# Score tiles moved into the edge between attention units, stacks split at column 256, row normalisations on ScalarE with their stores on SyncE

**Trace summary.** How to read it: one execution, slowest core, us unless ns; L and a number is a source line. 1 busy time by engine, 2 the same in 40 slices (tenths; PEclk the granted TensorE clock), 3 DMA queues, 4 the chain that set the end, 5 groups by cost and what they waited for, 6 DMA issues and landing times. The chain is left out here.

```text
span 2618.0 us, 66109 instructions
## 1 busy us (share of the span) xinstructions
PE 2390.5 (91%) x12293; PEld 1811.4 (69%) x12294; DVE 1320.6 (50%) x3649; ACT 1513.7 (58%) x3761; POOL 1323.3 (51%) x1292
## 2 busy tenths in 40 slices
PE   0699999999999689998999989994999999999998
PEld 0588888888888455565655656552788888888886
DVE  8655555555533444545445454452555555555432
ACT  5666666666655335445454454542666666666654
POOL 3256555555555215344453444544465555556554
PEclk9899999999999789999999999986999999999999
DMA  8677777777720234333333333331687777878500
GB/s 303 206 191 172 187 177 176 182 182 194 178 32 0 75 97 103 97 102 90 97 101 91 104 94 97 90 98 67 158 193 192 171 172 181 191 176 195 115 0 0
DMA packets 180757, 348.81 MB, mean 133 GB/s; under 512 B 46695, under 2 KB 97767, under 8 KB 179538
## 3 DMA queue, kind: packets, MB, share of 16 engines
q0 software_dynamic: 75968, 148.61, 26.8%
q1 hardware_dynamic: 93456, 189.91, 24.8%
q10 hardware_dynamic: 11266, 9.61, 1.3%
HBM read 227.68 MB, written 117.44 MB: 132 GB/s over the span
## 5 line engine op out<-in xcount | busy, mean ns | idle before, releaser
L564 PE MATMUL f_psg<-f_wh,f_xh 128*128 x1272 | 531.2, 418 | 5.4 <-DVE f_idle L725 5.3
L564 PE MATMUL f_psg<-f_wh,f_xl 128*128 x1272 | 501.0, 394 | 0.0
L564 PE MATMUL f_psg<-f_wl,f_xh 128*128 x1272 | 498.2, 392 | 0.0
L507 POOL DMA_INDIRECT f_xg<-xn_rows,f_it x318 | 353.3, 1111 | 176.0 <-issue 71.1
L515 POOL DMA_INDIRECT x_rows<-f_ob,f_it x159 | 252.9, 1591 | 259.8 <-ACT f_ob L661 122.3
L515 POOL DMA_INDIRECT out<-f_ob,f_it x159 | 253.9, 1597 | 256.7 <-ACT f_ob L661 120.3
L1420 DVE CUSTOM_DVE_ANT_0 a_psa<-a_psa,cst 128x384 f32<-128x384 f32 (+3 forms) x512 | 247.6, 504 | 248.5 <-PE a_psa L1127 238.6
L661 ACT ACTIVATE f_ob<-f_pso,f_wcol 128x512 f32<-128x512 f32 x318 | 219.4, 690 | 190.8 <-PE f_pso L578 190.5
L1291 ACT ACTIVATE a_pt<-a_psb 128x256 f32<-128x256 f32 (+3 forms) x512 | 213.7, 438 | 198.5 <-PE a_psb L1190 193.3
L1025 POOL TENSOR_TENSOR a_pt<-a_pt 128x256 f32<-128x256 f32 (+2 forms) x384 | 267.0, 732 | 100.4 <-PE a_psc L1155 95.1
L732 DVE TENSOR_TENSOR f_xl<-f_psx,f_xh 128x512 fp32r<-128x512 f32 x318 | 220.0, 692 | 130.8 <-ACT f_xh L642 130.8
(11 more groups left out here) (198 smaller groups left out, 4335.4 us busy)
## 6 DMA issues: line engine op xcount, KB each, us to landing
f_wraw<-w_in SPq DMA_DIRECT2D x128, 768.0 KB, 5.8
a_stq<-a_qk SPq DMA_DIRECT2D x128, 144.0 KB
a_stk<-a_qk SPq DMA_DIRECT2D x128, 144.0 KB
r_xt<-x_in SPq DMA_DIRECT2D x8, 1024.0 KB, 14.3
xn_rows<-r_xt SPq DMA_DIRECT2D x8, 1024.0 KB, 16.6
a_xt<-x_rows SPq DMA_DIRECT2D x8, 1024.0 KB, 5.3
a_x<-x_rows SPq DMA_DIRECT2D x8, 1024.0 KB, 5.6
out<-a_x POOLq DMA_DIRECT2D x8, 1024.0 KB, 4.9
```

The lines of the kernel that those rows point to most:

```text
L507: g.indirect_dma_start(xg[:, n % XB, :], None, xn_d, bass.IndirectOffsetOnAxis(it[:, n:n + 1], 0), bounds_check=tok_max, oob_is_err=False) ...
L564: mm = pe.matmul(psg[:, j, :], x[:, j, k, :], w[:, cols], start=(k == 0 and n == 0), stop=(k == DC - 1 and n == 2))
```

**Old kernel.**

- median of three runs: 2617.32 us (2615.89 to 2617.87)
- the profiled execution, its own time: 2619.76 us
- its span in the profile: 2618.0 us
- mean granted TensorE clock: 0.962
- TensorE (PE) busy: 2390.5 us, 91%
- ScalarE (ACT) busy: 1513.7 us, 58%
- VectorE (DVE) busy: 1320.6 us, 50%
- GpSimd (POOL) busy: 1323.3 us, 51%

**Task.**

```python
x = x + 0.5 * ffn(layernorm(x), ...)      # 4096 rows of 512, 32 experts, 4 per row
# attention: 8 batches, 512 positions, 16 heads of 32
q, k, v = split(layernorm(x) @ Wqkv.T + b_qkv)
scores = einsum('bqhd,bkhd->bhqk', q, k) * scale + alibi_bias[None, :, None, :]
p = softmax(where(causal, scores, -1e9))
x = x + (einsum('bhqk,bkhd->bqhd', p, v).reshape(B, S, D) @ Wout.T + b_out)
x = x + 0.5 * ffn(layernorm(x), ...)
```

**Modification.** Score tiles 0 and 1 (first unit of a batch) or 0 to 5 (other units) are issued between the pieces of the q projection in the edge, and the last context product and the sums of the unit before stand inside that edge as well. The maxima are transposed after tile 13. The stacks are copied in halves of 256 columns; the key bias comes from a copy in HBM with one transfer a half. The row of high parts of the maxima is stored by ScalarE, that of low parts by SyncE. Both row normalisations go from VectorE (subtract, multiply) to ScalarE (scale and bias, for which GpSimd computes minus mean times inverse deviation), and the stores of the normalised rows go from GpSimd to SyncE. ScalarE's function table is loaded by hand, once per stage. SyncE and ScalarE have the first batch written out ahead of their loop.

```diff
-    LATE = S - P
-    A_AT = {0: (0, 1), 1: (2, 3), 2: (4, 5), 3: (6,), 4: (7,), 5: (8,), 6: (9,), 7: (10,), 8: (11,), 9: (12,),
-            10: (13,), 11: (14,), 12: (15,)}
+    LATE = S // 2
+    EDGE = {0: {3: (0, 1)}, 1: {0: (0, 1), 1: (2, 3), 2: (4,), 3: (5,)}}
+    A_AT = {0: {0: (2, 3), 1: (4, 5), 2: (6, 7), 3: (8,), 4: (9,), 5: (10,), 6: (11,), 8: (12,), 9: (13,), 10: (14,),
+                11: (15,)},
+            1: {0: (6,), 1: (7,), 3: (8,), 4: (9,), 5: (10,), 6: (11,), 8: (12,), 9: (13,), 10: (14,), 11: (15,)}}
...
-    STATS_AT = {5: (0,), 7: (1,), 9: (2,), 12: (3, TB)}
-    DONE_AT = {3: 0, 4: 1, 6: 2, 8: 3}
-    ROW_AT, LOW_AT = {5: 0, 6: 1, 8: 2, 9: 3}, {12: 0, 13: 1, 14: 2, 15: 3}
+    STATS_AT = {1: (0,), 3: (1,), 5: (2,), 6: (3,), 8: (TB,)}
+    DONE_AT = {3: 0, 4: 1, 6: 2, 9: 3}
+    ROW_AT, LOW_AT = {1: 0, 3: 1, 6: 2, 10: 3}, {13: 0, 14: 1, 15: 2}
...
# SyncE, stacks()
-                    for done, cols, told in ((12, slice(0, LATE), s_stk), (16, slice(LATE, S), s_stl)):
+                    for done, cols, told in ((8, slice(0, LATE), s_stk), (16, slice(LATE, S), s_stl)):
...
-                        for r in range(2):
-                            sp.dma_start(raw(stk[3 * HD + r:3 * HD + r + 1, slot:slot + HG, cols]),
-                                         raw(bias_r[g4 * HG:(g4 + 1) * HG, r, cols])).then_inc(told, 16)
+                        sp.dma_start(raw(stk[3 * HD:3 * HD + 2, slot:slot + HG, cols]),
+                                     d["bhl"][g4 * HG:(g4 + 1) * HG, :, cols].rearrange("h r n -> r h n")
+                                     ).then_inc(told, 16)
+                        if maxima_too and done == 8:
+                            maxima_low(u - 1, (g4 + 1) % 2)
...
# TensorE, scores_row()
-                        if t == TB - 1 and i % HG == 0:
+                        if t == TB // 2 and i % HG == 0:
                             pe.wait_ge(s_stl, u * STK + STK)
...
# TensorE, the edge
-                        project(out, (g + 2) % NG, 0, (0,))
-                    if g:
-                        sums(bk, u - 1, g - 1)
-                    if p_on:
-                        project(out, (g + 2) % NG, 0, range(1, DC)).then_inc(s_w, 1)
+                    for k in range(DC):
+                        if p_on:
+                            mm = project(out, (g + 2) % NG, 0, (k,))
+                        if p_on and k == DC - 1:
+                            mm.then_inc(s_w, 1)
+                        if a_on and k in EDGE[g > 0]:
+                            scores_row(u + 1, (g + 1) % 2, *EDGE[g > 0][k])
+                        if g and k == 1:
+                            context(u - 1, g - 1, TB - 1)
+                            sums(bk, u - 1, g - 1)
...
-                            if a_on and n == (15 if x_on else 14):
+                            if a_on and n == 13:
                                 turn_maxima(bk, u + 1, g, (g + 1) % 2)
-                    context(u, g, TB - 1)
...
# ScalarE, the normalisations that VectorE did before
+                def normed(out, src, which, t):
+                    return a.activation(out, src, ACT.Identity, bias=rstd[:, which, 2, t:t + 1],
+                                        scale=rstd[:, which, 0, t:t + 1])
...
+                a.preload_act_table_set("natural_log_exp_and_others")
...
# SyncE, the stores of the rows that GpSimd issued before
+                def rows_out(b):
+                    for t in range(TB):
+                        sp.wait_ge(s_n2, b * TB + (t + 2))
+                        sp.sem_inc(s_spare_s, 1)
+                        sp.dma_start(d["xn"][ds(b * S + t * P, P), 0:D], xn[:, t, :]).then_inc(s_n2o[t], 16)
```

More of the change, by code:

```diff
@@ L96, in inverse_deviation @@
     g.tensor_scalar(rstd[:, 0, :], st[:, :, 7], EPS, None, ALU.add).then_inc(done, 1)
-    g.wait_ge(done, turn * 2 + 1)
+    g.tensor_scalar(rstd[:, 2, :], st[:, :, 6], -1.0, None, ALU.mult).then_inc(done, 1)
+    g.wait_ge(done, turn * 4 + 2)
     g.tensor_tensor(rstd[:, 0, :], rstd[:, 0, :], rstd[:, 1, :], ALU.pow).then_inc(done, 1)
+    g.wait_ge(done, turn * 4 + 3)
+    g.tensor_tensor(rstd[:, 2, :], rstd[:, 2, :], rstd[:, 0, :], ALU.mult).then_inc(done, 1)
 def route(nc, tb, const_d, idx_d, wk_d, x_d, x1_d, xn_d):
@@ L292, in _ @@
             def _(a):
+                a.preload_act_table_set("silu_and_others")
                 a.wait_ge(s_half, 1)
@@ L784, in attend @@
     CQ = 3 * D
-    STK = 16 * (2 * HG + 2)
+    STK = 16 * (2 * HG + 1)
     SCALE = float(HD) ** -0.5
     RX = TB
-    LATE = S - P
-    A_AT = {0: (0, 1), 1: (2, 3), 2: (4, 5), 3: (6,), 4: (7,), 5: (8,), 6: (9,), 7: (10,), 8: (11,), 9: (12,),
-            10: (13,), 11: (14,), 12: (15,)}
+    LATE = S // 2
[3 more added lines that the diff above has]
+            1: {0: (6,), 1: (7,), 3: (8,), 4: (9,), 5: (10,), 6: (11,), 8: (12,), 9: (13,), 10: (14,), 11: (15,)}}
     K_AT = {0: 0, 1: 1, 3: 2, 5: 3}
     X_AT = {9: 0, 10: 1, 12: 2, 14: 3}
-    STATS_AT = {5: (0,), 7: (1,), 9: (2,), 12: (3, TB)}
-    DONE_AT = {3: 0, 4: 1, 6: 2, 8: 3}
-    ROW_AT, LOW_AT = {5: 0, 6: 1, 8: 2, 9: 3}, {12: 0, 13: 1, 14: 2, 15: 3}
+    STATS_AT = {1: (0,), 3: (1,), 5: (2,), 6: (3,), 8: (TB,)}
+    DONE_AT = {3: 0, 4: 1, 6: 2, 9: 3}
+    ROW_AT, LOW_AT = {1: 0, 3: 1, 6: 2, 10: 3}, {13: 0, 14: 1, 15: 2}
     RY = TB
@@ L807, in uses @@
             if g == 1 and not last:
-                found += [("x", t) for t in range(TB)]
+                found += [("x", t) for t in range(TB - 1)]
             if not (last and g == 3):
                 found += [("m", g)]
+            if g == 1 and not last:
+                found += [("x", TB - 1)]
         if not last:
@@ L888, in attend @@
         x2 = sb("x2", [P, TB, D])
-        st, rstd = sb("st", [P, 2, 4, 8]), sb("rstd", [P, 2, 2, 4])
+        st, rstd = sb("st", [P, 2, 4, 8]), sb("rstd", [P, 2, 3, 4])
         s_spare_v, s_spare_g, s_spare_s = (tb["spare"][e] for e in "vgs")
@@ L927, in load_x, with maxima_low, stacks @@
                                  ).then_inc(s_xin, 16)
-                def stacks(u, g4):
+                def maxima_low(u, slot):
+                    sp.wait_ge(s_mh, u * 2 + 2)
+                    sp.dma_start(raw(stq[3 * HD + 3:3 * HD + 4, slot * HG:(slot + 1) * HG, :].rearrange(
+                        "a h (t q) -> a (h t) q", q=P)), raw(ml)).then_inc(s_mr, 16)
+                def stacks(u, g4, maxima_too=False):
                     slot = (g4 % 2) * HG
                     sp.wait_ge(s_qh, u + 1)
-                    for done, cols, told in ((12, slice(0, LATE), s_stk), (16, slice(LATE, S), s_stl)):
+                    for done, cols, told in ((8, slice(0, LATE), s_stk), (16, slice(LATE, S), s_stl)):
                         if not below(u, 2):
@@ L953, in residual @@
                                  ).then_inc(s_xr, 16)
+                def rows_out(b):
[3 more added lines that the diff above has]
+                        sp.dma_start(d["xn"][ds(b * S + t * P, P), 0:D], xn[:, t, :]).then_inc(s_n2o[t], 16)
                 def batch(b):
-                    last = whole(b)
+                    last = whole(b) and b == B - 1
                     for g in range(NG):
@@ L959, in batch @@
                             load_x(b + 1)
+                        if g == 0 and not (whole(b) and b == 0):
+                            rows_out(b - 1)
                         if not (last and g >= 2):
-                            stacks(b * NG + (g + 2), (g + 2) % NG)
+                            stacks(b * NG + (g + 2), (g + 2) % NG, True)
+                        elif g < 3:
+                            maxima_low(b * NG + g + 1, (g + 1) % 2)
                         if g == 1:
@@ L982, in _ @@
                 sp.wait_ge(s_c, 8)
+                sp.dma_start(d["bhl"], raw(bias_r)).then_inc(s_rows, 16)
+                sp.wait_ge(s_rows, 80)
                 stacks(0, 0)
@@ L989, in _ @@
                 sp.wait_ge(s_wl, len(pieces))
-                with sp.Fori(0, B - 1) as b:
+                batch(0)
+                with sp.Fori(1, B - 1) as b:
                     batch(b)
                 batch(B - 1)
+                rows_out(B - 1)
                 sp.wait_ge(s_x2o, 16 * B)
@@ L999, in inverse @@
                 def inverse(b, which, mom, rd):
+                    if which:
+                        g.wait_ge(s_n2, b * TB + 1)
+                        g.sem_inc(s_spare_g, 1)
+                    elif not (whole(b) and b == 0):
+                        g.wait_ge(s_xn, b * TB)
+                        g.sem_inc(s_spare_g, 1)
                     g.wait_ge(mom, b + 1)
@@ L1040, in outputs @@
                     g.dma_start(d["x2"][at, :].rearrange("(t p) n -> p t n", p=P), x2[:, :, :]).then_inc(s_x2o, 16)
[L1041 to L1044, removed]
                 def batch(b):
@@ L1078, in _ @@
                 g.tensor_tensor(bias_r[:, 1, :], bias, bias_r[:, 0, :].bitcast(F32), ALU.subtract).then_inc(s_c, 1)
```

(70 more changed lines are left out.)

**Outcome.** The kernel now needs 2.1% more time.

The kernel after takes 2672.06 us (median of 4, 2663.91 to 2676.02), the kernel before 2616.61 us on the same chip (2614.81 to 2617.87): a ratio of 1.0208, with a 95% interval of 1.0183 to 1.0233. It is 55 us slower where 30 us less were forecast.

A forecast was written before the change was run, and what follows sets the result against it. The prediction took TensorE to bound attention, losing time to waits for VectorE's maxima and a lower clock behind them. It summed 27 + 7 + 3 - 7 = 30 us gained, giving 2587 us, range 2564 to 2610 us.

The forecast's parts named there:

- VectorE's maxima cost 34.0 + 6.7 us: In attention, TensorE's waits for maxima in score tiles and edges, 40.7 us; two thirds were expected to go, 27 us.
- the lower clock costs 2 us a batch: Behind VectorE's busiest stretch in a batch's second unit; 14 us over seven batches, half expected back, 7 us.
- The stretch granted 0.58: A 5 us window in the next batch, read with one at 0.66 as clock loss of 2.1 and 1.7 us.
- the end of attention would give 3 us: Behind the last exponential, two table loads of 1.28 us would be gone, giving 3 us more.
- ScalarE would take the normalisations without loss: ScalarE fits them in the time its own table loads leave, two to a unit; no loss counted.
- SyncE's lateness would cost 7 us: New waits for stacks: nine issues, 5.7 us behind a unit's end, needed by tile 8; tile 0 needs the first half sooner.
- The way to the other side that it named: Stacks too late in every unit: 60 us of waits against 37 gained, ending at 2640 us; slower by over 0.2%: 0.09.
- the failed term: The 7 us put down against the change for new waits on SyncE's stack transfers.
- the sum: Gains of 27 us from maxima, 7 from clock and 3 at attention's end, less 7 of new waits: 30 us.

**Why the prediction was wrong.**

The kernel was forecast at 2587 us and 30 us faster; it is 55 us slower. The main cause of the measured outcome is that SyncE is still issuing the first half of the stacks when TensorE reaches score tile 0, which the change moved to the start of the edge. TensorE waits 47.8 us there, in 16 waits of up to 4.0 us, and behind each wait it runs for some microseconds at the lower clock. With four of the nine transfers of each first half left out, so that old keys stay in place, and the order of the rest kept, the kernel took 2591 us instead of 2672. With all nine issued, but four of them cut to 16 of 256 columns, it took 2656 us, so that some 65 of these 81 us belong to the four issues. With every copy complete and the moved tiles put at the end of the edge it took 2623 us.

The steps of the prediction, in its order:

- That VectorE's maxima cost 34.0 + 6.7 us and two thirds of it would go, 27 us, with normalisations of 1.23 us taken off VectorE eight times a batch: 1.23 us was the longest of them, and their means were 0.74 us (those transposed inside attention) and 0.54 us (those stored for the mixture step). The two waits fell further, to 6.1 and 0 us, but much of it came back at other places. TensorE's waits for the transposed maxima grew from 4.4 to 10.7 us, those for exponentials at the psb tiles from 2.5 to 19.0 us, and those for the last transposed rows from 1.4 to 11.0 us, while those of the sums and the context products fell from 16.6 to about 2 us. With the transfers left out, TensorE's idle time in seven batches was 9.4 us below that of before (45.6 against 55.0), with 4.0 us of stack waits in it.
- That the lower clock costs 2 us a batch, 14 us in seven, and half would come back, 7 us: the loss before was larger. The stretch granted 0.58, read beside the one granted 0.66, lies 85 us behind it, while a batch takes 108 us. It is another edge, the one ahead of the second unit, and each batch read has a low stretch at both. The place of the first, a batch later, was granted 0.69:

```profile
1320.00:1325.00 5.00, 5.00 (x20) 2.34 (x19) 0.00 (x0) 3.31 (x4) 0.00 (x0) 0.69 0.45 106
```

  Summed over windows of 1 us, busy time times the missing share of the clock was 33.5 us in seven batches before. That half would come back was wrong with the stack waits in place, since seven batches of the same matmuls were busy 21.2 us longer, and the loss was 54.5 us. With the transfers left out they were busy 12.7 us less than before (690.5 against 703.2).
- That the end of attention would give 3 us: it gave about 1 us. TensorE's waits for the last context and for the first gathered rows of the next stage went from 5.6 and 22.9 to 4.8 and 22.5 us. GpSimd now has four small steps instead of two ahead of the normalisation, and the longer of the two waits, which goes through the stores and the gathers, changed by 0.4 us only.
- That ScalarE would take the normalisations without loss: not tested by itself. The waits for the exponentials did grow, but they are there, 18.9 us in 38 waits, in the kernel that took 2591 us as well, so they are not what makes the change slower.
- That SyncE's lateness would cost 7 us: this is the step that failed. It measured 47.8 us of idle time, and together with the clock behind it 65 to 81 us. The prediction had the pieces, nine issues of 0.63 us, 5.7 us in all. It laid them against the wrong tile first: it took tile 8 and the second half as the tight one. In the kernel after all 16 stack waits stand at tile 0 and none at tile 8. It also did not ask what releases the first half. That is VectorE's low part of the key rows, late in the unit, which the change left where it was; so splitting at column 256 could start the copies at most 1.0 us earlier, and that in the edge ahead of the third unit, where the kernel after does not wait for them. Tile 0 moved from 12.2 and 8.5 us behind the end of that part (ahead of the second and the fourth unit) to 4.9 and 4.8 us behind it. From there on, nine issues take 5.6 us and the landing 1.4 to 1.6 us, and in the first unit of a batch the stores of the normalised rows add 1.3 us. TensorE was there 2.5 us (ahead of the fourth unit) or 3.4 us (ahead of the second) too early.
- The way to the other side that it named, 2 us in each of 30 units and 2640 us, was this very mechanism. It had twice as many waits at two thirds of their length, and left out the clock.

The issue time, not the bytes, sets the wait: with the four key transfers cut to 16 of 256 columns the waits stayed at 45.3 us. With the stores moved behind the first half the kernel took 2650 us, 22 us less. With the moved tiles at the end of the edge 16.9 us of waits for the stacks remained, now at tile 8, which needs the second half: that half was late as well, once the first no longer held TensorE up.

Without the failed term the sum was 27 + 7 + 3 = 37 us; with most of the stack waits out of the way 23 us (2614 to 2591) were measured, 9.4 us of idle time and 12.7 us of busy time over seven batches. If the 16 us that the kernel with the cut transfers gained at nearly the same waits stand in that figure too, about 7 us are left. So no run shows that the gains of the sum would have come.

The Trainium skill, page "DMA: Bandwidth & Descriptors", section "Issuing engines are not separate DMA queues", says that issuing from several engines saves only the sequencer's time, "which is usually small relative to the DMA itself". The trace does not agree for these transfers: nine take 5.6 us to issue and have landed 1.4 us after the last. The Trainium skill, page "Perfetto Trace Analysis", section "What "DMA-bound" means", lists as a case of its own that the issuing engine's track is solid. The trace agrees: SyncE's queue is solid from 1195.68 to 1207.69 us, with gaps of at most 0.15 us.

**What to carry to other kernels.**

When work is moved earlier, date both sides at the new place: when the engine arrives there, and when the last transfer that it waits for can have been issued and landed. That is the later of two releases, the freed buffer and the written source, plus the issues queued ahead, plus the landing; splitting a copy so that its buffer frees earlier gains nothing beyond the moment at which the source is written. A run of many transfers on one queue, each issued in about 0.6 us here at 96 KB and at 6 KB, is priced by the number of issues, and a store put ahead of it on the same queue delays all of it. A short wait of TensorE that recurs costs its length and a stretch at the lower clock behind it, here between half and nearly the whole of its length again. And such a wait can hide: in the kernel with four small transfers added to each first half, 1.2 us of delay raised the stack waits by 5.2 us in all and the time by 19 us, as TensorE reached some edges later, at the lower clock, and waited less there.

**What the runs showed of the hardware.**

- SyncE takes about 0.64 us from one issue to the next for a copy into 96 partitions, at 96 KB and at 6 KB alike; copies of 2 rows of 4 x 16 columns took about 0.37 us each (1.49 us for four).
- Behind the waits of 3.4 and 2.5 us (ahead of the second and the fourth unit) the clock was at its lower level, 1.2 of 2.4 GHz, for about 6.8 and 3.4 us. This is an estimate from the granted clock in two windows of 5 us at each wait, 0.75 and 0.57, then 0.87 and 0.79: (0.25 + 0.43) x 5 / 0.5 and (0.13 + 0.21) x 5 / 0.5. With the stack waits taken away seven batches ran the same matmuls in 690.5 us instead of 724.5 us of busy time. The Trainium skill, page "TensorE: Matmul & The Clock Gate", section "HAM oscillation — how this bites in real kernels", describes a clock that falls at waits for DMA and loses throughput so; these windows agree.
- Busy time times granted clock, summed over windows of 1 us in the seven batches, is nearly the same before (669.7 us), after (669.9 us) and with the four transfers left out (668.6 us), so that the clock accounts for the difference of busy time between these three. With the moved tiles at the end of the edge the product is 687.0 us, and what the 17 us more are stays open.
- How long the clock stays low is not given by the waits alone: two kernels with 47.8 and 45.3 us of stack waits differed by 15.4 us of busy time over seven batches. Behind waits of 3.0 to 3.5 us ahead of the second unit, the 8 us from the start of tile 0 were granted 0.58 or 0.59 in six of seven batches of the kernel after, and 0.79 in six of seven with the four transfers cut to 16 columns. Why is open.
